# A cross-attention, self-attention and feed-forward kernel: transposed rotary queries and a reordered query stage

## The chip, the cores and the metric

The kernel runs on one core of a Trainium2 chip. The metric is the device time of one execution in microseconds, as the median of several. All times below are microseconds unless marked otherwise.

## What is computed

The input x is 64 batches of 32 tokens of width 512, and each batch has a context of 257 rows. Three blocks follow each other with residual sums. All of it is float32 in and out.

```
x = x + cross_attention(layernorm(x), context, seg)     # this case's change lies here
x = x + self_attention(layernorm(x))
x = x + feed_forward(layernorm(x))                      # weights and activations quantised

# cross_attention, with 16 heads of 128, latents of 192 (query) and 128 (key), rotary width 64
kv_c   = kv @ W_kvc
q_c    = q @ W_dq
q_nope = q_c @ W_uq;  q_rope = rope(q_c @ W_qr)
k_nope = kv_c @ W_uk; v = kv_c @ W_uv; k_rope = rope(kv_c @ W_kr)
scores = (q_nope . k_nope + q_rope . k_rope) / sqrt(192), masked to a window of segment ids
out    = softmax(scores) @ v @ W_o
```

## The kernel before

The 2048 tokens are 16 tiles of 128 tokens, or four batches each. Cross attention has two blocks, `query_stage` (line 218) and `key_stage` (line 629), with a barrier of all engines between them. Each engine's program is written out by hand in its order, and engines meet only in semaphores. In the tables POOL is GpSimd, DVE is VectorE, ACT is ScalarE, SP is the engine that issues every DMA.

**First part of the query stage, latent and weights.** For each tile DVE takes the statistics (`norm_stats`, `norm_var`), GpSimd raises the variance to the power −0.5 (line 357), and DVE subtracts the mean and scales (`norm_tile`, line 387). TensorE transposes the tile (`turn`, line 536), ScalarE copies the result, and TensorE multiplies it with the down weights `wdq` (`latent`, lines 550 and 552). The weights are the stationary operand there, so that the latent comes out already transposed. Its 192 rows need two groups of matmuls, the second padded from 64 to 128 by loading the same columns twice. ScalarE and DVE split the latent into a high and a low half, `qh` and `ql`, because the matmuls of the query part run in a reduced float32 and take three or five products for one. Between the tiles TensorE makes one of 16 value products, of the value weights with a head of the output weights (`value_product`, line 544), in full float32, and these are split likewise into `wvo`. Value product h comes two tiles after tile h. After the last tile and the last value product come eight weight products of the query and key up weights (`product`, line 574), four with 128 rows and four with 64. Their inputs lie in `stage` where the output weights lay, so `WuqT` is loaded once six value products are done and `WukT` once ten are. The raw rotary and key weights are loaded behind those and split after the last value product (lines 488 to 491 and 423 to 427).

**Second part, the queries.** Four chunks of four tiles. For a tile TensorE makes two groups of rotary queries, with tokens as rows and 512 of the 1024 rotary columns each (`rotary_queries`, five matmuls a group), four heads of plain queries for the whole chunk (`plain_queries`, with the latent's columns as rows and 512 tokens as columns), and then eight transposes of the rotated rotary queries (`rotary_turn`, line 615). DVE multiplies by cosine and sine (`rope`, lines 451 to 454, of 512, 256 and 256 elements), GpSimd adds the two products (line 366), and ScalarE copies plain and turned rotary queries out of PSUM (lines 515 and 521). SP stores plain queries to `qn_d` in halves of a chunk and rotary queries to `qr_d` tile by tile. Before the block ends SP waits until every store has landed:

```
    sp.wait_ge(qn_out[u], 16 * CH)
    sp.wait_ge(qr_out[u], 16 * TILES // 2)
```

**The key stage** goes through 64 batches, eight to a pass of its loop. SP loads for each batch the context, the plain and rotary queries and a piece of the feed-forward weights. ScalarE and GpSimd split the context (`context_high`, `context_low`) into `cxs`, then the queries. TensorE's first work is `latent_keys(0)` (line 1031), which waits for `cxl_s`, the low half of the first context. Behind it come the rotary keys, the transposes of the keys, and the latent scores (line 1054), which wait for the low half of the queries. The first two contexts are loaded in the query stage already.

**The end.** The feed-forward block handles tile after tile. For the last one TensorE makes the down product of tile 14 (line 1824), waits for the quantised hidden values of tile 15, transposes them (`turn_h`, line 1815) and makes the last down product (`down`).

## Time and profile before

| | us |
|---|---|
| median of three runs | 1341.43 |
| lowest, highest | 1340.7, 1343.11 |
| the profiled execution, its own time | 1343.84 |
| its span, first to last instruction | 1342.1 |
| granted TensorE clock, mean over the span | 0.983 |

The profile is one execution. A span is counted from its first instruction, and some 1.7 us of the execution's own time lie around it. An instruction's line is that of the kernel before. Where a timeline merges instructions of one line, xN is their count, and "[a <-b]" is the idle time of the engine ahead of them and what ended it. A full float32 matmul is recorded as two passes, so that four of them stand as x8. Times of matmuls overlap, since they are pipelined: what one costs in a row is the distance between starts. A granted clock of 1.00 is 2.4 GHz and 0.50 is 1.2 GHz.

### The profile page before, as it was taken

Reading aid. Unit: us, or ns where it says so; the run is one execution under the profiler, and the core shown is the slowest. Engines: PE = TensorE matmul, PEld = TensorE weight load, DVE = VectorE, ACT = ScalarE, POOL = GpSimd, SP = SyncE. Lnnn points to the kernel's source line nnn. Section 1 sums busy time; section 2 is a strip of 40 time slices with the busy share of each in tenths; the row PEclk is TensorE's granted clock in tenths of the full one; section 3 lists DMA queues with packets and bytes.
Section 4 is the critical chain, followed back from the end, with each engine's and each line's share of the span. In section 5 each row is a group of like instructions: output and inputs, shape, how many; then the busy total and the mean of one; then the engine's idle time right before and its main releaser. Section 6 shows DMA issues by size and latency. Waiting matters only on the chain. (4 is left out here: it accounts for less than half of the span.)

```text
span 1342.1 us, 25869 instructions
## 1 busy us (share of the span) xinstructions
PE 1274.8 (95%) x8368; PEld 1038.8 (77%) x8386; DVE 918.4 (68%) x2542; ACT 825.1 (61%) x1684; POOL 762.9 (57%) x593
## 2 busy tenths in 40 slices
PE   7989995899999999999999999979999998899998
PEld 6778884799999999999999999757878776444444
DVE  6543332766666666666666666569999998788884
ACT  3434444877777777777777777334545455566665
POOL 1123335987787787787787787224545555344442
PEclk9989996999999999999999999989999999999999
DMA  7624445444344344344344343451111110000000
GB/s 240 219 84 201 204 188 191 150 142 144 122 148 143 120 148 143 120 148 143 120 148 143 120 150 113 157 205 48 48 49 68 47 48 1 8 24 23 23 16 32
DMA packets 95768, 153.90 MB, mean 115 GB/s; under 512 B 9184, under 2 KB 67424, under 8 KB 93664
## 3 DMA queue, kind: packets, MB, share of 16 engines
q1 hardware_dynamic: 95712, 153.18, 34.3%
q8 instruction: 32, 0.52, 0.2%
q14 instruction: 24, 0.20, 0.1%
HBM read 119.60 MB, written 33.55 MB: 114 GB/s over the span
## 5 line engine op out<-in xcount | busy, mean ns | idle before, releaser
L1100 PE MATMUL ps<-wvo,yt 128*128 128x512 f32 x768 | 209.4, 410 | 1.6 <-DVE yt L845 1.6
L776 POOL TENSOR_TENSOR stage<-stage,rinv 128x1024 f32<-128x1024 f32 x64 | 121.2, 1894 | 122.2 <-ACT stage L953 114.7
L1100 PEld LDWEIGHTS ps<-wvo,yt 128*128 128x128 f32 x768 | 144.2, 188 | 34.5 <-DVE yt L845 2.0
L945 ACT ACTIVATE stage<-stage,nb 128x257 f32<-128x257 f32 x256 | 128.1, 503 | 54.8 <-DVE nb L859 54.8
L1547 PE MATMUL s_ps<-self_wqkv,s_xnt 128*128 128x512 f32 x576 | 144.1, 404 | 3.1 <-ACT s_xnt L1461 1.8
L759 POOL TENSOR_TENSOR cxs<-cx,cxs 128x1028 fp32r<-128x1028 f32 x64 | 140.6, 2197 | 0.9 <-ACT cxs L933 0.8
L1547 PEld LDWEIGHTS s_ps<-self_wqkv,s_xnt 128*128 128x128 f32 x576 | 107.5, 191 | 30.1 <-ACT self_wqkv L1518 1.8
L1054 PE MATMUL ps<-kvt,qn 128*128 128x256 f32 x768 | 128.9, 290 | 0.0
L836 DVE TENSOR_TENSOR pt<-ps,pt 128x512 fp32r<-128x512 f32 x128 | 88.3, 691 | 54.9 <-ACT pt L972 53.0
L1031 PE MATMUL ps<-cxs,wkvc 128*128 128x258 f32 x768 | 104.7, 286 | 12.0 <-POOL cxs L759 12.0
L859 DVE CUSTOM_DVE_ANT_0 stage<-ps,stage 128x256 f32<-128x256 f32 x256 | 109.8, 481 | 8.6 <-issue 8.6
L1695 POOL TENSOR_TENSOR f_hq<-f_h,negmagic 128x2048 bf16<-128x2048 f32 x15 | 54.0, 3599 | 96.9 <-ACT f_h L1796 96.9
L1031 PEld LDWEIGHTS ps<-cxs,wkvc 128*128 128x128 f32 x768 | 98.8, 193 | 12.3 <-POOL cxs L759 12.3
L1054 PEld LDWEIGHTS ps<-kvt,qn 128*128 128x128 f32 x768 | 105.4, 191 | 0.0
L366 POOL TENSOR_TENSOR ln_buf<-ln_buf 128x512 f32<-128x512 f32 x32 | 41.3, 1291 | 108.7 <-DVE ln_buf L454 108.7
L1091 PE MATMUL ps<-pt,kvr 128*128 128x512 f32 x384 | 99.9, 395 | 0.3 <-ACT pt L972 0.2
L770 POOL TENSOR_TENSOR qn<-stage,qn 128x512 fp32r<-128x512 f32 x64 | 83.0, 1297 | 5.2 <-ACT qn L938 0.2
L972 ACT CAST pt<-ps 128x512 fp32r<-128x512 f32 x128 | 75.4, 590 | 17.1 <-PE ps L1078 16.8
L958 ACT CAST kvr<-ps 128x512 fp32r<-128x512 f32 x64 | 37.6, 588 | 76.2 <-PE ps L1049 76.2
L827 DVE SCALAR_TENSOR_TENSOR kp<-ps,tk 128x256 f32<-128x256 f32 x64 | 31.2, 488 | 77.7 <-PE ps L1041 77.7
L772 POOL TENSOR_TENSOR qrt<-stage,qrt 64x512 fp32r<-64x512 f32 x64 | 82.4, 1288 | 0.4 <-ACT qrt L940 0.4
L515 ACT COPY stage<-ps_q 128x512 f32<-128x512 f32 x64 | 37.7, 588 | 71.4 <-PE ps_q L608 71.4
(216 smaller groups left out, 3258.9 us busy)
## 6 DMA issues: line engine op xcount, KB each, us to landing
cx<-in_ctxT SPq DMA_DIRECT2D x64, 514.0 KB, 4.3
qn_d<-stage SPq DMA_DIRECT2D x8, 2048.0 KB, 6.3
stage<-qn_d SPq DMA_DIRECT2D x128, 128.0 KB, 2.3
stage<-qr_d SPq DMA_DIRECT2D x128, 128.0 KB, 2.8
stage<-in_Wffn SPq DMA_DIRECT2D x64, 192.0 KB, 2.9
stage<-in_Wffn SPq DMA_DIRECT2D x16, 768.0 KB, 4.7
qr_d<-ln_buf SPq DMA_DIRECT2D x16, 512.0 KB, 4.7
ln_buf<-in_x SPq DMA_DIRECT2D x16, 256.0 KB, 4.1
```

The source lines that it names most:

```text
L759: pool.tensor_tensor(cxs[:, u, 1, :, 0:LK], cx[:, u, :].rearrange("p (c n) -> p c n", c=DC), cxs[:, u, 0, :, 0:LK].bitcast(F32), ALU.subtr ...
L770: pool.tensor_tensor(qn[:, u, 1, :], qn_l[:, u, :], qn[:, u, 0, :].bitcast(F32), ALU.subtract).then_inc(qnl_s, 1)
L772: pool.tensor_tensor(qrt[0:R, u, :], qr_l[0:R, u, :], qrt[0:R, u, :].bitcast(F32), ALU.subtract).then_inc(qrl_s, 1)
L776: pool.tensor_tensor(pr[:, u, :, 0:LM], pr[:, u, :, 0:LM], rinv[:, u, :].rearrange("p (a b) -> p a b", b=1).to_broadcast([P, 4, LM]), ALU. ...
L836: last = dve.tensor_tensor(pt[:, 1, k, :], (PT0, PT1)[k], pt[:, 0, k, :].bitcast(F32), ALU.subtract)
L859: last = dve.tensor_tensor_reduce(pr[:, u, g, 0:LM], S[:, g, :], mask[:, u, :], -XSCALE, pr[:, u, g, LM:LK], ALU.add, ALU.min, nb[:, u, g: ...
L945: last = act.activation(pr[:, u, g, :], pr[:, u, g, :], ACT.Exp, bias=nb[:, u, g:g + 1], scale=-1.0, accum_out=rsum[:, u, g:g + 1])
L1031: last = pe.matmul(KV[:, 0:LK + 1], wkvc[:, a, c, :], cxs[:, u, b, c, :], start=(i + c == 0), stop=(i == 2 and c == DC - 1))
L1054: pe.matmul(S[:, g, :], qn[:, u, a, g * P:(g + 1) * P], kvt[:, b, 0:LM], start=(i == 0), stop=False)
L1091: last = pe.matmul(OB, kvr[:, r, a, k, :], pt[:, b, k, :], start=(i == 0), stop=(i == 5))
L1100: last = pe.matmul(CB, yt[:, ty, b, k, :], wvo[:, a, head(k), :], start=(k + i == 0), stop=(k == H - 1 and i == 2))
L1547: last = pe.matmul(bank, xnt[:, a, c, :], wqkv[:, b, i, c, :], start=(k + c == 0), stop=(k + c == 2 + DC - 1))
```

## The change

In the first part of the query stage:

- The statistics run two tiles ahead. The subtraction of the mean goes to GpSimd (line 387 of the new kernel), and the scale by the inverse deviation is applied when ScalarE copies the latent out of PSUM (`latent_copy`).
- The down product is turned round: the token tile is stationary and `wdq`, 192 columns, moves. The latent comes out with tokens as rows, so `latent_turn` adds two transposes a tile.
- Value product h comes six tiles after tile h, and the last five are interleaved with the first five weight products, which have six banks of PSUM in place of four.
- The raw rotary and key weights are loaded early and split in tiles 4 to 8.

In the second part, the rotary queries are computed with rotary columns as rows and 512 tokens as columns, eight groups a chunk. The columns are sorted when the weights are split, so that rotation swaps halves of the partitions. `rotary_turn` and its copies are gone, GpSimd writes its sum into the buffer of the stores, and `qr_d` has another layout that is stored in four pieces of 32 partitions. The rotary tables are transposed on TensorE once.

Between the stages, the first context is split within the last chunk, and SP no longer waits for the last half chunk's stores. They are awaited in the key stage by SP ahead of its second pass, by GpSimd ahead of its first write over the plain queries' buffer, and by ScalarE at batch 3. The pieces of `stage` are dealt out anew for that. At the end, 24 and 6 transposes whose result nobody reads (`idle_turns`) stand before the last `turn_h` and the last `down`.

```diff
+                 lambda i: stage[:, 2048 * (2, 1, 0, 3)[i]:2048 * (2, 1, 0, 3)[i] + 2048],
...
+def idle_turns(pe, bank, ident, count):
+    for i in range(count):
+        pe.transpose(bank[:, (i % 4) * P:(i % 4 + 1) * P], ident, ident)
...
-        qr_d = nc.dram_tensor("qr_d", (P, B, 8 * LQ), F32).ap()
+        qr_d = nc.dram_tensor("qr_d", (R, 2, B, 8 * LQ), F32).ap()
...
+    area = sb("queries_or_context", [P, 4 * DC * (LK + 1)], F32R)
+    cxs = area.rearrange("p (u a c n) -> p u a c n", u=2, a=2, c=DC)
...
+    qr_st = ln_buf.rearrange("p (u b j q) -> p u b j q", u=2, b=16, j=4)
...
+                load_x(4)
+                sp.dma_start(wkvc_st, Wkvc.rearrange("p c n -> p (c n)")).then_inc(wraw_in, 16)
+                sp.dma_start(wkr_st, Wkr2).then_inc(wraw_in, 16)
+                load_x(5)
                 sp.dma_start(wuv_st[:], WuvT).then_inc(wuv_in, 16)
-                load_out(0)
-                load_out(2)
-                for t in range(4, TILES):
+                for t in range(6, TILES):
                     load_x(t)
...
+                    if t < 14:
+                        h = 2 * (t - 6)
+                        if h == 10:
+                            sp.wait_ge(wql_s, 4)
+                        load_out(h)
+                sp.wait_ge(prep_s, 6)
...
+                sp.wait_ge(set_s, 5)
+                sp.wait_ge(qt_s, TILES)
...
+                    for g in range(2):
+                        sp.wait_ge(qn_cp, 16 * c + 8 * (g + 1))
+                        sp.dma_start(qn_d[g, :, bass.ds(16 * c, 16), :], qn_st[:, g].rearrange("p b h q -> p b (h q)")).then_inc(qn_out[g], 16)
+                        sp.wait_ge(qr_sum, 8 * c + 4 * (g + 1))
+                        for i in range(4):
+                            a, w = i // 2, i % 2
+                            sp.dma_start(qr_d[HR * a:HR * a + HR, w, bass.ds(16 * c, 16), 128 * g:128 * g + 128],
+                                         qr_st[HR * i:HR * i + HR, g].rearrange("p b j q -> p b (j q)")).then_inc(qr_out[g], 16)
...
-                sp.wait_ge(k_in, 64)
+                sp.wait_ge(k_in, 48)
                 for u in range(2):
-                    sp.wait_ge(qn_out[u], 16 * CH)
-                    sp.wait_ge(qr_out[u], 16 * TILES // 2)
+                    sp.wait_ge(qn_out[u], 16 * (CH - u))
+                    sp.wait_ge(qr_out[u], 64 * (CH - u))
...
+                for t in range(TILES):
+                    i = t % 4
                     pool.wait_ge(ve_s, t + 1)
-                    pool.tensor_tensor(rstd[:], veps[:], power[:], ALU.pow).then_inc(rstd_s, 1)
+                    after(pool, xt_s, t - 1)
+                    pool.tensor_tensor(xn[:, t % 2, :], xt_in[:, i, :], mv[:, i, 0:1].to_broadcast([P, D]), ALU.subtract).then_inc(xn_s, 1)
+                    after(pool, qcc_s, t - 3)
+                    pool.tensor_tensor(rstd[:, i:i + 1], veps[:, i:i + 1], power[:], ALU.pow).then_inc(rstd_s, 1)
...
+                        if j % 4 == 0:
+                            after(pool, qr_out[j // 4], 64 * c)
+                        if isinstance(c, int) and c == CH - 1 and j == 4:
+                            pool.tensor_copy(cxs[:, 0, :, :, LK:LK + 1], ident[:, 0:2 * DC].rearrange("p (a c n) -> p a c n", a=2, n=1))
+                            pool.wait_ge(cxh_s, 1)
+                            pool.tensor_tensor(cxs[:, 0, 1, :, 0:LK], cx[:, 0, :].rearrange("p (c n) -> p c n", c=DC),
+                                               cxs[:, 0, 0, :, 0:LK].bitcast(F32), ALU.subtract).then_inc(cxl_s, 1)
+                        pool.tensor_tensor(qr_st[:, j // 4, :, j % 4, :], rc[:, j % 2, :].rearrange("p (b q) -> p b q", b=16),
+                                           rs_[:, j % 2, :].rearrange("p (b q) -> p b q", b=16), ALU.add).then_inc(qr_sum, 1)
...
+                for t in range(TILES):
+                    if t < TILES - 2:
+                        norm_stats(t + 2)
+                        norm_var(t + 2)
+                    if t >= 3:
+                        latent_low(t - 3)
+                    if 5 <= t < 9:
+                        raw_low(t - 5)
+                    if t >= VL + 2:
+                        value_low(t - VL - 2)
+                for t in range(TILES - 3, TILES):
+                    latent_low(t)
...
+                        after(dve, qr_sum, 8 * c + j - 1)
+                        bank = ps[:, 4 + j % 4, :].rearrange("p (b q) -> p b q", q=LQ)
...
+                        dve.tensor_tensor(rc[:, u, :].rearrange("p (b q) -> p b q", q=LQ), bank, tab(0, slice(0, P)), ALU.mult)
+                        dve.tensor_tensor(rs_[low, u, :].rearrange("p (b q) -> p b q", q=LQ), bank[high], tab(1, high), ALU.mult)
+                        dve.tensor_tensor(rs_[high, u, :].rearrange("p (b q) -> p b q", q=LQ), bank[low], tab(1, low),
                                           ALU.mult).then_inc(qr_read, 1)
...
+                def latent_copy(t):
+                    u = t % 2
+                    act.wait_ge(qc_s, t + 1)
+                    after(act, qt_s, t - 1)
+                    act.wait_ge(rstd_s, t + 1)
+                    scale = rstd[:, t % 4:t % 4 + 1]
+                    act.activation(qct[:, u, 0:QC], ps[:, 6 + u, 0:QC], ACT.Identity, scale=scale)
+                    act.activation(qct[:, u, QC:2 * P], ps[:, 6 + u, P:QC], ACT.Identity, scale=scale).then_inc(qcc_s, 1)
...
+                    for k in range(16):
+                        act.wait_ge(qn_done, 16 * c + k + 1)
+                        if isinstance(c, int) and c == CH - 1 and k == 4:
+                            act.wait_ge(cx_in[0], 16)
+                            act.copy(cxs[:, 0, 0, :, 0:LK], cx[:, 0, :].rearrange("p (c n) -> p c n", c=DC)).then_inc(cxh_s, 1)
...
+                def latent(t):
+                    u = t % 2
+                    pe.wait_ge(xtc_s, t + 1)
+                    after(pe, qcc_s, t - 1)
+                    for c in range(DC):
+                        last = pe.matmul(ps[:, 6 + u, 0:QC], xnt[:, u, c, :], wdq[:, c, :], start=(c == 0), stop=(c == DC - 1))
+                    last.then_inc(qc_s, 1)
+
+                def latent_turn(t):
+                    u = t % 2
+                    pe.wait_ge(qcc_s, t + 1)
+                    if t == 0:
+                        pe.wait_ge(set_s, 6)
+                    after(pe, ql_s, t - 1)
+                    for k in range(2):
+                        last = pe.transpose(ps[:, 2 + u, k * P:(k + 1) * P], qct[:, u, k * P:(k + 1) * P], ident[:])
+                    last.then_inc(qt_s, 1)
...
-                    after(pe, prepl_s, h - 1)
+                    if h >= 2:
+                        pe.wait_ge(prepl_s, value_place(h - 2) + 1)
...
+                        latent(t - 1)
+                    if t >= VL:
+                        value_product(t - VL)
+                latent_turn(TILES - 2)
+                latent(TILES - 1)
+                value_product(10)
+                latent_turn(TILES - 1)
 
                 def product(i):
                     what, g = items[i]
-                    after(pe, prepl_s, H + i - NBANK + 1)
+                    if i < 6:
+                        pe.wait_ge((ql_s, xtc_s, qcc_s)[i // 2], TILES - 1 + i % 2)
+                    else:
+                        pe.wait_ge(prepl_s, product_place(i - 6) + 1)
                     m0, m = (0, P) if what == "qn0" else (P, QC1)
...
+                for k in range(5):
+                    value_product(11 + k)
+                    if k == 0:
+                        pe.wait_ge(wuqk_in, 32)
+                    product(k)
+                for i in range(5, len(items)):
...
+                def rotary_queries(c, j):
+                    cols = slice(P * j, P * j + P)
+                    bank = ps[:, 4 + j % 4, :]
+                    after(pe, qr_read, 8 * c + j - 3)
+                    pe.matmul(bank, wqr0[:, 0, cols], qh[:, c, 0, :], start=True, stop=False)
+                    pe.matmul(bank, wqr0[:, 0, cols], ql[:, c, 0, :], start=False, stop=False)
+                    pe.matmul(bank, wqr0[:, 1, cols], qh[:, c, 0, :], start=False, stop=False)
+                    pe.matmul(bank, wqr1[:, cols], qh[:, c, 1, :], start=False, stop=False)
+                    pe.matmul(bank, wqr1[:, cols], ql[:, c, 1, :], start=False, stop=True).then_inc(qr_done, 1)
...
+                for c in range(CH):
                     for i in range(4):
...
                         for k in range(4 * i, 4 * i + 4):
                             plain_queries(c, k)
-                        rotary_turn(t)
...
+                        for j in range(2 * i, 2 * i + 2):
+                            rotary_queries(c, j)
...
+                for u in range(2):
+                    sp.wait_ge(qn_out[u], 16 * (TILES // 4))
+                    sp.wait_ge(qr_out[u], 64 * (TILES // 4))
...
-                context_low(0, 0)
...
+                pool.wait_ge(qn_out[1], 16 * (TILES // 4))
...
+                        if isinstance(p, int) and n == 3:
+                            for i in range(2):
+                                act.wait_ge(qr_out[i], 64 * (TILES // 4))
...
-                context_high(0, 16, 0)
...
+                idle_turns(pe, XT, identb, 24)
                 turn_h(TILES - 1)
+                idle_turns(pe, XT, identb, 6)
                 down(TILES - 1)
```

The order of TensorE at the end of the tiles, before. `ln_buf` holds the tokens, `cx` the down weights, `stage` and `wuv_st` the weights of a value product.

```order
L536 MATMUL ps_q<-ident,ln_buf 128x128 x4
L550 MATMUL ps_q<-ln_buf,cx 128x128 x4
L552 MATMUL ps_q<-ln_buf,cx 128x128 x4
L544 MATMUL ps_q<-stage,wuv_st 128x512
L550 MATMUL ps_q<-ln_buf,cx 128x128 x4
L552 MATMUL ps_q<-ln_buf,cx 128x128 x4
L544 MATMUL ps_q<-stage,wuv_st 128x512 x2
```

And now, at the same place. L609 are the tile's transposes, L627 those of the latent.

```order
L609 MATMUL ps_q<-ident,ln_buf 128x128 x4
L627 MATMUL ps_q<-ident,cx 128x128 x2
L617 MATMUL ps_q<-cx,ln_buf 128x192 x4
L636 MATMUL ps_q<-stage,wuv_st 128x512
L627 MATMUL ps_q<-ident,cx 128x128 x2
L617 MATMUL ps_q<-cx,ln_buf 128x192 x4
L636 MATMUL ps_q<-stage,wuv_st 128x512
```

The eight matmuls of 128 columns are four of 192, and two transposes of an earlier tile's latent stand ahead of them. The last value product of a full tile is the tenth in the new order and the fourteenth in the old.

The order of TensorE behind the last tile, before: L574 are the weight products.

```order
L550 MATMUL ps_q<-ln_buf,cx 128x128 x4
L552 MATMUL ps_q<-ln_buf,cx 128x128 x4
L544 MATMUL ps_q<-stage,wuv_st 128x512 x2
L574 MATMUL ps_q<-stage 128x128 x16
L574 MATMUL ps_q<-stage 64x128 x16
L593 MATMUL ps_q<-wqr,qh 128x512
```

And now, L666 being the weight products:

```order
L627 MATMUL ps_q<-ident,cx 128x128 x2
L636 MATMUL ps_q<-stage,wuv_st 128x512
L666 MATMUL ps_q<-stage 128x128 x4
L636 MATMUL ps_q<-stage,wuv_st 128x512
L666 MATMUL ps_q<-stage 128x128 x4
L636 MATMUL ps_q<-stage,wuv_st 128x512
L666 MATMUL ps_q<-stage 128x128 x4
L636 MATMUL ps_q<-stage,wuv_st 128x512
L666 MATMUL ps_q<-stage 128x128 x4
L636 MATMUL ps_q<-stage,wuv_st 128x512
L666 MATMUL ps_q<-stage 64x128 x16
L696 MATMUL ps_q<-queries_or_context,wn 128x512
```

Five value products are left there in place of two, and they alternate with the weight products. The first matmuls behind them are plain queries, no longer rotary ones.

The order of the loads on SP, before:

```order
L293 DMA ln_buf<-in_x 128x512 x2
L300 DMA cx<-in_Wdq 128x4x192
L301 DMA cx<-in_Wdq 128x4x64
L293 DMA ln_buf<-in_x 128x512 x2
L304 DMA wuv_st<-in_WuvT 128x2048
L296 DMA stage<-in_Wo 128x1024 x2
L293 DMA ln_buf<-in_x 128x512 x2
L296 DMA stage<-in_Wo 128x1024
```

And now:

```order
L321 DMA ln_buf<-in_x 128x512 x2
L328 DMA cx<-in_Wdq 128x768
L329 DMA cx<-in_tab_q 128x96
L321 DMA ln_buf<-in_x 128x512 x2
L332 DMA stage<-in_Wqr 128x1024
L333 DMA stage<-in_Wqr 64x1024
L334 DMA stage<-in_Wqr 64x1024
L321 DMA ln_buf<-in_x 128x512
L336 DMA stage<-in_Wkvc 128x512
L337 DMA stage<-in_Wkr 128x128
L321 DMA ln_buf<-in_x 128x512
L339 DMA wuv_st<-in_WuvT 128x2048
```

The rotary and key weights moved ahead of the value weights, and the output weights come one load a tile from tile 6 on.

## Rows read from the trace of the kernel before

**Rows 1.** The page, part 1: busy us, share of the span, instructions.

```profile
PE 1274.8 (95%) x8368; PEld 1038.8 (77%) x8386; DVE 918.4 (68%) x2542; ACT 825.1 (61%) x1684; POOL 762.9 (57%) x593
```

**Rows 2.** Windows: from:to, length, busy us (instructions) of each engine, granted clock, DMA share, GB/s.

```profile
14.00:16.00 2.00, 1.96 (x12) 1.13 (x11) 0.79 (x2) 0.38 (x2) 0.00 (x0) 1.00 1.03 410
20.00:40.00 20.00, 20.00 (x148) 16.84 (x147) 15.92 (x50) 9.52 (x20) 3.31 (x6) 1.00 0.68 232
60.00:80.00 20.00, 12.40 (x70) 11.09 (x71) 9.87 (x15) 7.57 (x13) 0.00 (x0) 0.83 0.28 84
74.00:76.00 2.00, 2.00 (x11) 2.00 (x10) 0.98 (x2) 0.58 (x1) 0.00 (x0) 0.50 0.00 0
206.00:208.00 2.00, 0.00 (x0) 0.00 (x0) 0.00 (x0) 0.00 (x0) 0.00 (x0) 0.73 0.93 393
1334.00:1336.00 2.00, 2.00 (x7) 0.64 (x5) 0.00 (x0) 0.29 (x1) 0.00 (x0) 0.50 0.00 0
```

**Rows 3.** Timeline of TensorE, one tile: start, length, idle before and releaser in brackets.

```profile
53.47 0.60 PE L536 MATMUL ps_q<-ident,ln_buf 128*128 128x128 f32 x4
53.91 1.06 PE L550 MATMUL ps_q<-ln_buf,cx 128*128 128x128 f32 x8
54.80 1.06 PE L552 MATMUL ps_q<-ln_buf,cx 128*128 128x128 f32 x8
55.70 1.02 PE L544 MATMUL ps_q<-stage,wuv_st 128*128 128x512 f32 x2
56.56 1.05 PE L550 MATMUL ps_q<-ln_buf,cx 128*128 128x128 f32 x8
```

**Rows 4.** Timeline of TensorE, end of the weights and first query matmul.

```profile
71.08 6.68 PE L574 MATMUL ps_q<-stage 128*64 128x128 f32 x32 [4.55 <-DVE wn L439]
79.19 0.47 PE L593 MATMUL ps_q<-wqr,qh 128*128 128x512 f32 x1 [1.43 <-issue]
```

**Rows 5.** Timeline of TensorE inside the query part.

```profile
84.75 0.39 PE L608 MATMUL ps_q<-ql,wn 128*128 128x512 f32 x1
...
86.12 1.03 PE L615 MATMUL ps_q<-ident,ln_buf 128*128 128x128 f32 x8
```

**Rows 6.** Timeline of all engines, from the queries to the key stage.

```profile
203.47 0.33 SPq L339 DMA_DIRECT2D qr_d<-ln_buf  x1
...
211.22 1.05 ACT L933 CAST cxs<-cx 128x1028 fp32r<-128x1028 f32 x1 [7.93 <-PEq L288]
...
213.99 0.62 ACT L938 CAST qn<-stage 128x512 fp32r<-128x512 f32 x1 [1.73 <-DMA stage<-qn_d]
...
214.58 2.95 PE L1031 MATMUL ps<-cxs,wkvc 128*128 128x258 f32 x12 [12.02 <-POOL cxs L759]
...
219.61 1.61 PE L1054 MATMUL ps<-kvt,qn 128*128 128x256 f32 x6
```

**Rows 7.** Timeline of TensorE, the last tile.

```profile
1326.64 3.62 PE L1824 MATMUL f_y<-wt,f_hqt 128*128 128x512 bf16 x15
1331.70 1.39 PE L1815 MATMUL f_ht<-stage,f_hq 128*128 128x128 bf16 x16 [1.45 <-DVE f_hq L1764]
1333.43 3.17 PE L1824 MATMUL f_y<-wt,f_hqt 128*128 128x512 bf16 x7 [0.34 <-ACT f_hqt L1774]
```

**Rows 8.** Timeline of DVE, statistics of tile 4.

```profile
15.21 0.69 DVE L375 BATCH_NORM_STATS2 stats<-ln_buf 128x6 f32<-128x512 f32 x1 [1.41 <-DMA ln_buf<-in_x]
```

**Rows 9.** One line: count, shortest, median and longest ns, first and last start.

```profile
L113 POOL TENSOR_TENSOR stage<-stage,negmagic x16: 1038/1042/1043, 1127.4 to 1312.4; 128x512 bf16<-128x512 f32 x16
```

**Rows 10.** Groups by line, 84 to 200 us: busy us, mean ns, idle before.

```profile
L366 POOL TENSOR_TENSOR ln_buf<-ln_buf 128x512 f32<-128x512 f32 x30 | 38.7, 1291 | 76.7 <-DVE ln_buf L454 76.7
...
L451 DVE TENSOR_TENSOR ln_buf<-ps_q,tq 128x512 f32<-128x512 f32 x31 | 21.5, 692 | 76.3 <-PE ps_q L597 51.5 <-POOL ln_buf L366 24.7
```

**Rows 11.** DMA issues of the page and the DMA view: count, KB each, us to landing.

```profile
qn_d<-stage SPq DMA_DIRECT2D x8, 2048.0 KB, 6.3
...
stage<-in_WukT SPq DMA_DIRECT2D x1, 1024.0 KB, 5.1
```

371 lines of the change are left out of this document (166 added, 205 removed).

## The prediction

> **What bounds the kernel now.** I read the page's busy shares first. TensorE is busy for 95% of the span [rows 1], so only two things can help: less TensorE work, or the removal of TensorE's few idle or half-clock stretches. Next I read the table of windows over the first 280 us, to find those stretches. In a window inside the weight and latent part TensorE has all 20 of 20 us. DVE has 15.9, ScalarE 9.5 and GpSimd 3.3. The window from 60 to 80 us has only 12.4 us of TensorE, at a granted clock of 0.83 [rows 2]. Then I read the timeline of TensorE through one tile of the first part, one tile of the query part, the join to the key stage, and the end.
>
> One tile of the first part is four transposes, eight and eight passes of the down product, and one value product, with no gap between them. The starts give 0.44 + 0.89 + 0.90 + 0.86 = 3.09 us [rows 3]. Behind that part lies a hole. TensorE has only the weight products left, waits for DVE 4.55 us, comes back at a granted clock of 0.50 (1.2 GHz, the lower of its two levels), and starts the queries at 79.19 us [rows 2, 4]. The query part is a full TensorE again, with 30 matmuls and eight transposes per tile [rows 5]. It ends at 202.56 us. Then TensorE stands 12.02 us until the first context's low half is there [rows 6]. At the very end the last down product runs at 0.50 again [rows 2, 7].
>
> **Part 1: latent and weights, to the first query matmul.** The four steps follow the new order.
>
> (a) Start. The five smaller weight loads now go ahead of the value weights. Before, tile 4 (counted from 0) was ready for its statistics at 15.21 us, after 3.93 MB had been asked for up to it, and the DMA moved 410 GB/s then [rows 8, 2]. In the new order 4.70 MB lie up to tile 6, which is 0.77 MB more, or 1.9 us: 17.1 us. Statistics and variance take 0.7 + 0.5 us. The subtraction on GpSimd isn't in the trace. The nearest rows are 1.04 us for 512 elements with a broadcast operand [rows 9] and 1.29 us for two full operands [rows 10]. I take 1.1, since the new one has a broadcast operand too. Tile 6, the first with a value product, so starts on TensorE at 19.5 us.
>
> (b) Ten tiles, 6 to 15. The four transposes stay (0.44) and so does a value product (0.86). The down product becomes 4 matmuls of 192 columns, in 8 passes. A pass of 128 columns takes 0.112 us and one of 512 takes 0.43 [rows 3], so 192 columns lie between 0.165 (on that line) and 0.22 (twice the shorter). I take 0.165, because the two known widths leave almost no fixed part: 1.32 us. The two new transposes of the latent are 0.22. The sum is 2.84 us a tile, against 3.09. The other engines must keep up. The window holds 6.5 tiles: ScalarE 9.5/6.5 = 1.5 us, plus two short scaled copies in place of none, at most 0.4 us each; DVE 2.5 less the removed normalisation; GpSimd 0.5 plus the 1.1 [rows 2]. All stay under 2.84, ScalarE and DVE by about half a microsecond. The added wait is that of the latent's transposes for ScalarE's copy. In the order below, a value product and the next tile's four transposes (1.30 us) lie in between, which covers a copy and its hand-overs of about 1 us. If that cover went, the value product would stand behind the wait. So tile 15 ends at 19.5 + 28.4 = 47.9 us.
>
> (c) The second up-weight load still needs the tenth value product, now the last thing of tile 15. Its landing took 5.1 us [rows 11]: 53.0 us. TensorE has 3.3 us of work meanwhile and idles some 1.9 us. This is a new stall. Nothing else is late behind it, since the rotary and key weights are converted long before.
>
> (d) Four value products at 0.86 and eight weight products. Four of these took 6.68 us at 0.50, hence 0.84 each at full clock [rows 2, 4]; the wider half I put at 0.95. That is 3.4 + 7.2 = 10.6 us. ScalarE's and DVE's 0.6 and 0.7 us for each of the twelve hide behind them, but for the last, with its wait of 1.43 us [rows 4]. The queries start at 53.0 + 10.6 + 1.4 = 65.0 us instead of 79.19: **−14.2 us**. Bounds: −17 if the stall of (c) vanishes and tile 6 starts 1 us earlier, −10 if each of the ten tiles loses 0.4 us to the new waits.
>
> **Part 2: the queries.** Six matmuls take 86.12 − 84.75 = 1.37 us, so one takes 0.228 [rows 5]. Their number stays 480: between 108.7 and 109.4 us, I take 108.9. The 128 transposes go. Before, the part took 202.56 − 79.19 = 123.4 us, so this is **−14.5 us**. The covers: for two rotary groups DVE now has six operations of 512 elements, four of them on half the partitions, and the trace's one of that width is 0.69 us [rows 10]. That makes 4.1 us, plus 2.6 us on GpSimd beside it, in the 6.8 us that TensorE needs for 30 matmuls. Four banks lie in between. ScalarE keeps 16 copies and loses eight. The first context's split goes into the last chunk: 1.05 us on ScalarE and the rest of the 3.36 us up to TensorE's start on GpSimd [rows 6]. Both have more idle time than that in a half chunk. On SP's queue a half chunk of 13.6 us carries one store of 2 MB (6.3 us to landing [rows 11]) and 1 MB in four stores. If this cover fails, DVE becomes the bound; I put the worst at −12.
>
> **Part 3: the join.** Call TensorE's end E. Before, the key stage began at E+8.66 (ScalarE's first cast), TensorE at E+12.02 and its latent scores at E+17.05 [rows 6]. Now the last two rotary groups leave DVE at about E+3.0 and GpSimd at E+4.4. SP then issues four stores. One took 0.33 us [rows 6], and I allow up to twice that, so the stage ends at E+6.9. It no longer waits for the landing. The context is already split, so TensorE starts at once: 5.0 us sooner. But the scores need the queries too. Their first cast began 2.8 us behind the start of the stage, and then come 0.62 + 1.29 us [rows 6, 10], so they are ready at E+11.6 if the loads find the DMA free. The four stores hold it for 2.6 us at 410 GB/s, some 0.7 to 1 us past the loads' issue. I take **−4.3 us**, with bounds −5.0 (no delay) and −1. The clock does not change this: it fell already in the window from 206 us, some E+5 [rows 2], and so TensorE comes back at 1.2 GHz either way.
>
> At this place a rule speaks against the change. The new store of rotary queries is read from 32 partitions, the old one from 128, and the old one is the only one in the trace. The Trainium skill (page SBUF — State Buffer, section on the DMA port swizzle) says that bandwidth goes by how many of the 16 ports the partitions reach, that 32 partitions in a row reach eight, and that such transfers were measured at 189 GB/s at 1 MiB. By that each of the four would take 1.4 us and not 0.64, and this term would be about −1.5. No row of the trace shows a transfer from 32 partitions.
>
> **Part 4: the end.** Between the down product of tile 14 and the last transposes TensorE waited 1.45 us, and behind them the last 16 matmuls took 5.23 us, against 3.62 for the 16 before [rows 7]. The 24 idle transposes fill that wait. The 16 real ones took 1.39 us in two halves with a wait between, so 24 take 2.1 us at most, and without the wait I put them at 1.5: they delay the real ones by next to nothing. Six more, 0.35 us, fit the 0.34 us before the down product. If the clock then stays up, this is **−1.5 us**; bounds −1.7 and +0.6, the latter with the clock down all the same.
>
> Sum: −14.2 − 14.5 − 4.3 − 1.5 = −34.5 us. The profiled execution took 1343.84 us (span 1342.1), which becomes 1309.3. The median of the runs shown is 2.4 us lower, 1341.43, so I forecast **1306.9 us**.
>
> **The rivals.**
> A. The preparation loses part of its gain. TensorE's idle 1.9 us of step (c) could drop the clock, as the 4.55 us did before, where products then ran at 0.50 [rows 2, 4]; of the 6.68 us that four products took there, half was lost: 3.3 us. Or the ten tiles run at 3.1 us each, another 2.6 us. For it: the weight splits come on top of DVE's and ScalarE's work in tiles 4 to 8. Against: the wait is less than half as long as the one ahead of those products. 1310 to 1313 us.
> B. The last stores hold back the query loads, because a store from 32 partitions runs at half the rate of one from 128: their 1 MB then takes 5.1 us and not 2.6, and the loads land some 3 us later. The decider is the time from the issue of the four stores to their landing. 1309.8 us.
> C. The change doesn't do what it says at the ends: the idle turns leave the clock at 0.50 and the early split only moves the wait to the queries. Then parts 3 and 4 give 1 us together: 1311.7 us.
> D. Slower. The 32-partition stores become the bound of the query part, as ScalarE and GpSimd wait for a landed store before they refill its buffer. A half chunk would have to grow from 13.6 us to 13.6 + (34.5 + 2.7)/8 = 18.3 us to be slower by 0.2%. With 2 MB at 410 GB/s (5.1 us) four stores would have 13.2 us, so the point is 3.3 us each, or 79 GB/s. At 4 us each the half chunk takes 21.1 us and the kernel 1367 us. Against it: 410 GB/s with all partitions, so it needs a fivefold loss of rate.
>
> **How the numbers follow.** Forecast 0.60, A 0.20, B 0.10, C 0.05, D 0.03, and 0.02 for what I haven't seen, half of it no change and half slower. The range takes the bounds of the parts: −17 − 14.5 − 5 − 1.7 = −38 at one end, and −10 − 12 − 1 + 0 = −23 at the other, so 1303 to 1318.5 us. It holds A, B and C. All but D and the last case are faster by over 0.2%, about what a measurement of this kernel can tell from no change: faster 0.95, same 0.01, slower 0.04.
>
> **What would show it.** Step by step: value products starting near 21 us; a tile period of 2.84 us; one wait of about 2 us for the second up weights at full clock; the first query matmul at 65 us; no gap in 109 us; TensorE at E+7 and the latent scores at E+12.7; the last 16 matmuls in 3.6 us. I am wrong if the tiles run at 3 us or more, if DVE or GpSimd hold a rotary group, if a landed store is waited for within the query part, or if the key stage's loop of eight batches changes its period.

## The result, and the profile after

| | before | after |
|---|---|---|
| median, measured together | 1341.8 | 1322.14 |
| lowest, highest of four | 1340.7, 1343.11 | 1321.2, 1323.77 |
| ratio of the medians, 95% interval | | 0.9854, 0.9837 to 0.9872 |
| the profiled execution, its span | 1343.84, 1342.1 | 1321.21, 1319.4 |
| granted TensorE clock, mean over the span | 0.983 | 0.987 |

The kernel is 19.7 us faster. I had forecast 1306.9 us with a range up to 1318.5, so 15.2 us of the gain are missing, and the result lies outside the range. Between the two profiled executions the difference is 22.6 us, where the sum had 34.5: there 11.9 us are missing. The other 3.3 us are the spread of executions: the profiled one before lay 2.4 us above the median that I used, and the one after lies 0.9 below its own.

The windows of the kernel after, with the columns of [rows 2]: from and to, length, busy us and instructions of PE, PEld, DVE, ACT and POOL, granted clock, DMA share, GB/s.

```profile
14.00:16.00 2.00, 1.72 (x12) 1.62 (x12) 1.44 (x7) 1.05 (x4) 1.73 (x3) 1.00 0.99 407
20.00:40.00 20.00, 16.25 (x91) 12.55 (x90) 15.99 (x46) 12.35 (x33) 11.22 (x14) 1.00 0.67 241
28.00:33.00 5.00, 1.75 (x11) 1.51 (x11) 4.81 (x13) 1.96 (x6) 3.59 (x4) 1.00 0.01 2
60.00:80.00 20.00, 18.57 (x105) 14.62 (x104) 10.94 (x17) 9.44 (x17) 0.15 (x1) 1.00 0.07 25
1312.00:1314.00 2.00, 2.00 (x11) 0.88 (x9) 0.00 (x0) 0.27 (x1) 0.00 (x0) 1.00 0.00 0
```

Two holes of [rows 2] are gone: from 60 to 80 us TensorE works for 18.57 us at full clock, where it had 12.40 at 0.83, and the last matmuls run at full clock too. But the stretch from 20 to 40 us, which was full before, now lacks 3.75 us of TensorE. The third row has it: from 28 to 33 us TensorE works for 1.75 us of 5, and DVE for 4.81. DVE is the bound there, which the forecast did not have. DMA is idle in it, since SP's queue waits too, for the low parts of the raw weights.

The timeline of TensorE in these tiles, and then the start of the queries. Its columns are start, length, engine, line and operation, and in brackets the idle time before and its releaser.

```profile
23.45 1.02 PE L636 MATMUL ps_q<-stage,wuv_st 128*128 128x512 f32 x2
...
28.71 0.41 PE L627 MATMUL ps_q<-ident,cx 128*128 128x128 f32 x2 [0.92 <-DVE ql L430]
28.95 1.47 PE L617 MATMUL ps_q<-cx,ln_buf 128*128 128x192 f32 x8
32.96 1.10 PE L636 MATMUL ps_q<-stage,wuv_st 128*128 128x512 f32 x2 [2.54 <-DVE wvo L450]
...
50.52 1.02 PE L636 MATMUL ps_q<-stage,wuv_st 128*128 128x512 f32 x2
...
53.33 1.02 PE L636 MATMUL ps_q<-stage,wuv_st 128*128 128x512 f32 x2
...
59.22 1.16 PE L666 MATMUL ps_q<-stage 128*128 128x128 f32 x8 [0.16 <-DMA stage<-in_WukT]
...
71.57 0.47 PE L696 MATMUL ps_q<-queries_or_context,wn 128*128 128x512 f32 x1 [1.43 <-issue]
```

Late in the part the tile period is 53.33 − 50.52 = 2.81 us, as worked out. From value product 0 (23.45) to 9 (53.33), however, nine periods take 29.88 us and not 25.4. Of the lost 4.5 us, 3.8 lie between value products 1 and 2 (26.33 to 32.96 us), where TensorE waits twice for DVE, 0.92 and 2.54 us. The other 0.7 us are spread over the periods around them. The next view is DVE's timeline, the low parts of the raw weights in tiles 5 to 8:

```profile
21.18 1.96 DVE L437 TENSOR_TENSOR wqr<-stage,wqr 128x512 fp32r<-128x512 f32 x2
24.66 1.86 DVE L440 TENSOR_TENSOR wqr<-stage,wqr 64x512 fp32r<-64x512 f32 x2
28.49 1.35 DVE L442 TENSOR_TENSOR wkvc<-stage,wkvc 128x512 fp32r<-128x512 f32 x1
31.26 0.95 DVE L445 TENSOR_TENSOR wkr<-stage,wkr 128x128 fp32r<-128x128 f32 x1
```

The same operations in the kernel before, which made them behind the tile loop with GpSimd idle:

```profile
67.03 0.69 DVE L423 TENSOR_TENSOR wkvc<-stage,wkvc 128x512 fp32r<-128x512 f32 x1 [4.42 <-ACT wqr L491]
67.64 1.22 DVE L425 TENSOR_TENSOR wqr<-stage,wqr 128x1024 fp32r<-128x1024 f32 x1
68.78 0.28 DVE L426 TENSOR_TENSOR wkr<-stage,wkr 128x128 fp32r<-128x128 f32 x1
69.08 1.22 DVE L427 TENSOR_TENSOR wqr<-stage,wqr 64x1024 fp32r<-64x1024 f32 x1
```

Together 3.4 us have become 6.1. The smallest shows it best: 0.28 us became 0.95.

The query part goes from 71.57 to E = 182.52 us and takes 110.95 us. The join of the kernel after, as timelines of GpSimd, SP's queue, TensorE and ScalarE:

```profile
185.70 1.26 POOL L404 TENSOR_TENSOR ln_buf<-wuv_st 128x512 f32<-128x512 f32 x1 [0.86 <-DVE wuv_st L502]
...
187.24 3.10 SPq L366 DMA_DIRECT2D qr_d<-ln_buf  x4
191.11 1.88 SPq L792 DMA_DIRECT2D stage<-qn_d  x2
...
191.14 2.92 PE L1114 MATMUL ps<-queries_or_context,wkvc 128*128 128x258 f32 x12 [8.62 <-PEq L316]
...
194.88 0.62 ACT L1019 CAST qn<-stage 128x512 fp32r<-128x512 f32 x1 [14.05 <-DMA stage<-qn_d]
...
196.91 1.65 PE L1137 MATMUL ps<-kvt,qn 128*128 128x256 f32 x6 [0.57 <-POOL qn L852]
```

TensorE restarts at E+8.62 and not E+7. GpSimd's last sum ends at E+4.4, as worked out. SP begins its issues 0.28 us later, is busy with them for 3.10 us where the forecast allowed 2.5, and TensorE follows 0.80 us behind their end. The four issues one by one, as count, shortest, median and longest in ns:

```profile
L366 SPq DMA_DIRECT2D qr_d<-ln_buf x4: 315/558/1102, 187.2 to 189.2; - x4
```

The first two take 315 and 333 ns, like the one in the kernel before; the third takes 782 and the fourth 1102. The rest of the 3.10 us are the gaps between them. The latent scores come at E+14.4 and not E+12.7, which is that same delay: from the restart to the scores it is 5.8 us, and the forecast had 5.7.

At the end, the answer to [rows 7]:

```profile
1304.62 3.62 PE L1907 MATMUL f_y<-wt,f_hqt 128*128 128x512 bf16 x15
1308.08 1.50 PE L165 MATMUL f_xt<-stage 128*128 128x128 bf16 x24
1309.69 1.38 PE L1898 MATMUL f_ht<-stage,f_hq 128*128 128x128 bf16 x16
1310.90 0.50 PE L165 MATMUL f_xt<-stage 128*128 128x128 bf16 x6
1311.64 3.40 PE L1907 MATMUL f_y<-wt,f_hqt 128*128 128x512 bf16 x15 [0.24 <-ACT f_hqt L1857]
```

Here the forecast held: the 24 idle transposes take 1.50 us, and the last product takes 3.4 us at full clock.

### The profile page after: what moved, and what is told of

It reads as the page before. It is cut to its first block and busy times, and to the rows that moved or that the text cites. A ratio compares the mean times of both kernels' runs of the same rounds, so it can differ in the third digit from the quotient of the medians.

```text
span 1319.4 us, 25295 instructions
## 1 busy us (share of the span) xinstructions
PE 1257.2 (95%) x8175; PEld 1019.1 (77%) x8194; DVE 937.6 (71%) x2531; ACT 815.0 (62%) x1687; POOL 780.4 (59%) x609
## 5 line engine op out<-in xcount | busy, mean ns | idle before, releaser
L1183 PEld LDWEIGHTS ps<-wvo,yt 128*128 128x128 f32 x768 | 144.2, 188 | 34.5 <-DVE yt L926 2.0
L841 POOL TENSOR_TENSOR queries_or_context<-cx,queries_or_context 128x1028 fp32r<-128x1028 f32 x63 | 138.1, 2192 | 0.1
L1114 PE MATMUL ps<-queries_or_context,wkvc 128*128 128x258 f32 x768 | 104.5, 286 | 8.6 <-PEq L316 8.6
L1114 PEld LDWEIGHTS ps<-queries_or_context,wkvc 128*128 128x128 f32 x768 | 98.6, 192 | 9.0 <-issue 9.0
L404 POOL TENSOR_TENSOR ln_buf<-wuv_st 128x512 f32<-128x512 f32 x32 | 41.4, 1294 | 91.0 <-DVE wuv_st L502 91.0
```

The lines of the kernel that those rows point to most:

```text
L841: pool.tensor_tensor(cxs[:, u, 1, :, 0:LK], cx[:, u, :].rearrange("p (c n) -> p c n", c=DC), cxs[:, u, 0, :, 0:LK].bitcast(F32), ALU.subtr ...
L1114: last = pe.matmul(KV[:, 0:LK + 1], wkvc[:, a, c, :], cxs[:, u, b, c, :], start=(i + c == 0), stop=(i == 2 and c == DC - 1))
L1183: last = pe.matmul(CB, yt[:, ty, b, k, :], wvo[:, a, head(k), :], start=(k + i == 0), stop=(k == H - 1 and i == 2))
```

## The experiments

A place in time is given from each kernel's own trace; "the part" is the query part. The medians, all against the kernel before:

| run | median | ratio, 95% interval |
|---|---|---|
| e2_mean_on_dve | 1322.34 | 0.9849, 0.9832 to 0.9865 |
| e3_splits_spread | 1320.52 | 0.9837, 0.982 to 0.9853 |
| e6_no_idle_turns | 1323.25 | 0.9858, 0.984 to 0.9876 |
| e7_late_stores | 1321.74 | 0.985, 0.9833 to 0.9868 |
| e9_splits_early | 1319.67 | 0.9836, 0.9817 to 0.9856 |
| e10_stores_after_batch3 | 1317.54 | 0.9809, 0.9794 to 0.9824 |
| e11_early_and_latent_first | 1319.37 | 0.9826, 0.9811 to 0.9841 |
| e12_best | 1314.63 | 0.9787, 0.9773 to 0.98 |
| e14_early_and_late_stores | 1314.24 | 0.9798, 0.9783 to 0.9812 |
| e16_padded | 1311.91 | 0.9771, 0.9758 to 0.9784 |
| e17_own_tensor_both | 1313.82 | 0.9778, 0.9765 to 0.9791 |

The kernel before was measured again beside each group of runs, with medians of 1341.8 to 1342.7 us, so two rows of different groups compare to about 1 us. The other six, e1 (1319.56 us), e4 (1403.53), e5 (1324.39), e8 (1322.61), e13 (1335.29) and e15 (1320.13), were executed once. They are read by their traces.

### The stall of the first part

**e1_no_splits.**

```
-                        for d, r, h in zip(grouped(wqr0[:, 1, :]), halves(wqr0_st), grouped(wqr0[:, 0, :])):
-                            last = dve.tensor_tensor(d, r, h.bitcast(F32), ALU.subtract)
+                        last = dve.memset(wqr0[:, 1, :].bitcast(F32), 0.0)
...
```

> The changed kernel, but DVE's low parts of the raw weights (line 437 to 445, 6.1 us of DVE in tiles 5 to 8 of the changed kernel) are left out: four fills with zeros stand in their place, so the low parts of these weights don't count in the result. Theory (the splits make DVE late, and TensorE then waits for value product 2's bank and for the latent's low part): the two waits of 0.92 and 2.54 us at tiles 7 and 8 go, the tile period there falls to about 2.85 us, and the first query matmul comes at 66.5 to 68 us instead of 71.6. Rival (ScalarE's casts of the raw weights or the late loads of x make the wait): the waits stay within 0.5 us, and the queries start at 71 to 71.6 us.

Measured: the waits for DVE shrink to 0.38 and 0.23 us, and the nine periods from value product 0 to 9 take 51.45 − 25.02 = 26.43 us instead of 29.88. So the splits make most of the stall, 3.45 of 4.5 us. The fills that stand in their place still take DVE 2.5 us, and a part of the rest may be theirs. The queries start at 69.65 us, between the two expectations. In this execution the x of tile 6 was there 1.6 us later (value product 0 at 25.02 us).

**e2_mean_on_dve.**

```
-                    pool.tensor_tensor(xn[:, t % 2, :], xt_in[:, i, :], mv[:, i, 0:1].to_broadcast([P, D]), ALU.subtract).then_inc(xn_s, 1)
...
+                    dve.tensor_scalar(xn[:, t % 2, :], xt_in[:, t % 4, :], mv[:, t % 4, 0:1], None, ALU.subtract).then_inc(xn_s, 1)
```

> The changed kernel, with the subtraction of the mean back on DVE; GpSimd keeps only the power. Theory (contention: GpSimd's subtraction, which reads SBUF for 1 us in each tile, doubles DVE's splits with two SBUF operands): the six split operations take 3.4 us together again and not 6.1, the power 0.55 us and not 1.0; DVE has 0.3 to 0.6 us more of its own in each tile, so the queries start between 68 and 71 us. Rival (the durations go by the operands' layout, not by the neighbour): the splits still take about 6 us, DVE is later still, and the queries start at 72 us or later.

Measured, DVE's timeline of this run:

```profile
21.82 1.27 DVE L437 TENSOR_TENSOR wqr<-stage,wqr 128x512 fp32r<-128x512 f32 x2
25.27 1.29 DVE L440 TENSOR_TENSOR wqr<-stage,wqr 64x512 fp32r<-64x512 f32 x2
28.50 0.67 DVE L442 TENSOR_TENSOR wkvc<-stage,wkvc 128x512 fp32r<-128x512 f32 x1
30.99 0.27 DVE L445 TENSOR_TENSOR wkr<-stage,wkr 128x128 fp32r<-128x128 f32 x1
```

3.5 us again, so the neighbour on GpSimd made them slow. In the kernel after, the subtraction there ran from 31.03 to 32.07 us, and the split that started at 31.26 ended at 32.21, which is 0.14 us behind it. Alone it takes 0.27 or 0.28, so it can't have run freely while the subtraction lasted. The Trainium skill (page SBUF — State Buffer, section "Who interferes with whom") says that a DVE instruction with two inputs in SBUF and a GpSimd instruction that reads SBUF exclude each other, and that whichever issues first blocks the other fully; by that rule, the traces agree. But nothing is won: DVE has 0.48 us more in every tile, TensorE still waits 1.58 us at value product 2, the nine periods take 29.69 us, and the queries start at 71.93 us, outside my 68 to 71. GpSimd's power took 0.72 us in these tiles, and not the 0.55 that I expected.

**e3_splits_spread.** One of the six operations in each tile. The last output weights are loaded two tiles later, for which SP and two more engines wait for six operations in place of four.

```
-                    if 5 <= t < 9:
-                        raw_low(t - 5)
                     if t >= VL + 2:
                         value_low(t - VL - 2)
+                    if 5 <= t < 11:
+                        raw_low(t - 5)
...
```

> The changed kernel, with the six split operations spread over tiles 5 to 10, one in each, behind the value product's low part instead of ahead of it, and the last three pairs of Wo loaded two tiles later. Theory (the stall is one of order and of a burst of work on DVE): same total duration of the splits, some 5 to 6 us, but no wait of TensorE above 0.5 us at tiles 7 and 8, the queries start at 67 to 68.5 us, the kernel 3 to 4 us faster than the changed one. Rival (DVE is short of time over the whole of tiles 5 to 15): the same time is lost in several waits of 0.3 to 0.6 us, start at 70.5 to 71.6 us.

Measured: queries at 69.73 us. The wait at value product 2 halves to 1.20 us. A new one of 0.86 us comes at 42.96, since the load of x for tile 14 stands on SP's queue behind the wait for the raw weights. Neither expectation is met. The nine periods take 27.99 us, 2.6 above the 25.4: spreading the burst won less than half of the loss, and beside value products DVE is still short of time.

**e9_splits_early.**

```
-                    if 5 <= t < 9:
-                        raw_low(t - 5)
+                    if 3 <= t < 7:
+                        raw_low(t - 3)
...
-                    if 4 <= t < 8:
-                        raw_high(t - 4)
+                    if 2 <= t < 6:
+                        raw_high(t - 2)
```

> The changed kernel with the raw weights' high and low parts made two tiles earlier (ScalarE in tiles 2 to 5, DVE in 3 to 6), where both engines wait for x from DMA. Theory (only the pile of splits on top of value_low in tiles 7 and 8 stalls TensorE): from the first value product to the tenth 26 to 27 us instead of 29.9, no wait over 0.5 us, queries start at 68 to 69 us, kernel 3 us faster than the changed one. Rival (DVE's later statistics of tiles 6 and 7 delay the start as much as is gained): VP0 1.5 us or more later than in the changed kernel (25 us), gain under 1.5 us.

Measured, TensorE's timeline of this run, first and tenth value product and the start of the queries:

```profile
24.42 1.02 PE L636 MATMUL ps_q<-stage,wuv_st 128*128 128x512 f32 x2
...
49.90 1.02 PE L636 MATMUL ps_q<-stage,wuv_st 128*128 128x512 f32 x2
...
68.24 0.47 PE L696 MATMUL ps_q<-queries_or_context,wn 128*128 128x512 f32 x1 [1.44 <-issue]
```

25.48 us, or nine periods of 2.83: the stall is gone. The splits are as slow as ever (1.89, 1.85, 1.35 and 0.95 us), but they now stand ahead of the value products' own splits, where DVE waited for x. Value product 0 comes 1.0 us later, and the queries start 3.3 us sooner.

**e11_early_and_latent_first.** As e9, and on TensorE:

```
+                    if t >= 1:
+                        latent(t - 1)
                     if t >= 2:
                         latent_turn(t - 2)
-                    if t >= 1:
-                        latent(t - 1)
```

> As the run with the splits two tiles earlier, and TensorE's order within a tile changed: the down product ahead of the transposes of the latent. Theory (in the first tiles, which have no value product, TensorE waits 0.3 to 1.2 us for the latent's copy, and the down product can cover it): no wait ahead of the latent's transposes, value product 0 at 23 to 23.5 us instead of 24.4, queries start 1 us sooner, near 67.2 us. Rival (the loads of x bound those tiles): value product 0 at 24.2 us or later, no gain, or a new wait in later tiles because ScalarE and DVE get the latent 1.3 us later.

Measured: value product 0 at 23.66 us, 0.8 sooner than in e9, and a new wait of 1.20 us for DVE at value product 2. Queries at 68.71 us: no gain. This is the new wait that the rival named.

### The join

**e7_late_stores** and **e8_two_queues.**

```
                         sp.wait_ge(qr_sum, 8 * c + 4 * (g + 1))
+                        if last:
+                            break
...
+                        if isinstance(p, int) and n == 1:
+                            for i in range(4):
+                                LATE["store"](sp, i)
```

`LATE["store"](sp, i)` issues one of the four. The second piece stands in the key stage's `load`, behind the second batch's loads, and is e7's alone. In e8 SP issues stores 0 and 1 at the old place and ScalarE, behind its last copy, 2 and 3.

> The changed kernel, but the last half chunk's four rotary stores are issued in the key stage, behind the loads for the first two batches. Theory (SP's four issues of 0.78 us each hold the barrier, and the whole join with it): the key stage begins at E+5.0 to 5.5 instead of E+8.6, the latent scores at E+11 instead of E+14.4, the kernel 3.0 to 3.5 us faster than the changed one. Rival (the issues only hide a wait for the clock or for data, such as the first context's scores, DVE's tables or the loads' landing): barrier earlier, but scores at E+13 or later, gain under 1.5 us.

> The changed kernel with two of the last four rotary stores issued by ScalarE in place of SP. Theory (a store of this form costs its queue about 0.78 us of issue): the key stage begins at E+6.9 to 7.1, 1.6 us sooner than in the changed kernel, and latent scores at E+12.9. Rival (what is limited is shared, as the DMA rings' writing of descriptors, not SP): issue durations double to 1.5 us on both, and the stage begins at E+8.2 or later.

Measured in e7: restart at E+4.92, latent scores at E+9.93, 4.5 us sooner. And yet the first out product (line 1183 of the kernel after, the key stage's first product with `wvo`) starts at E+69.4, against E+69.9, and the median is 0.4 us lower. That place has a spread of its own: in nine traces with the restart at E+8.6 it lies between E+69.6 and E+70.8. The gain was given back within the next batches. SP's queue and TensorE of e7:

```profile
192.96 4.01 SPq L278 DMA_DIRECT2D qr_d<-ln_buf  x4
197.01 0.59 SPq L800 DMA_DIRECT2D cx<-in_ctxT  x1
...
207.34 0.70 PE L1159 MATMUL ps<-kps,fold 128*128 128x256 f32 x2 [2.12 <-ACT kps L1057]
```

The four stores now delay the third batch's loads by 4.01 us. TensorE waits 2.12 us at 207 us, and the granted clock, which had come back to 1.00 at 202 us, falls again (0.84 and 0.73 in the next two stretches of 4 us). In e8 two stores take SP 0.85 us and ScalarE 0.94, beside each other. That is neither the theory's 0.78 us for each nor the rival's 1.5, and the restart comes at E+5.97, sooner than both had it. But the two query loads issued next then take SP 2.40 us, against 0.84 in e7, where no store stands ahead of them, and the scores come at E+13.6. So a store has no fixed issue time: what was saved on the stores was paid at the issues behind them. What limits these isn't shown.

**e10_stores_after_batch3.** The same, behind the query loads of the fourth batch. Against e7:

```
-                        if isinstance(p, int) and n == 1:
+                        if isinstance(p, int) and n == 3:
```

> As the run with the last four rotary stores in the key stage, but behind the query loads of the fourth batch, where SP's queue waits for 4 us anyway. Theory (their 4.0 us on SP ahead of the third batch's loads made TensorE wait 2.1 us and drop its clock again near 206 us, and gave the join's gain back): TensorE restarts at E+4.9, latent scores at E+10, no second fall of the clock, first out product at E+65 to 66.5 instead of E+69.9, kernel 3.5 to 4.5 us faster than the changed one. Rival (the first three batches are bound by other things, such as DVE's and ScalarE's work on cold pipelines, whatever SP does): first out product at E+69 or later, gain under 1 us.

Measured: restart E+4.92, scores E+9.92, first out product E+66.2, median 1317.54, 4.6 us below the kernel after. So the four issues held the join by 3.7 us: 3.10 us of SP, and 0.6 of hand-overs around them. Where the four are put decides whether it is a gain.

**e14_early_and_late_stores** and **e12_best** (e9 with e10, and e11 with e10).

> The splits two tiles earlier and the last rotary stores behind the fourth batch's loads, with TensorE's order within a tile as in the changed kernel. Theory (putting the down product ahead of the latent's transposes gained nothing, since it brought its own wait of 1.20 us at value product 2): same as the kernel with all three within 0.5 us, median 1314 to 1315 us. Rival (that order does help by its 0.7 us earlier value product 0): 1 us slower or more than the one with all three.

> All three together: splits two tiles earlier, the down product ahead of the latent's transposes, the last rotary stores behind the fourth batch's loads. If each keeps its own gain (3.3, 1.0 and 4.0 us), the kernel comes to 1313 to 1315 us median, 7 to 9 us below the changed one and 0.9785 to 0.980 of the kernel before; if the third only moves a wait, 1317 to 1318.5 us.

Measured: queries at 68.52 and 68.50 us, medians 1314.24 and 1314.63 us. The gains of e9 and e10 (2.5 and 4.6 us by their medians) add up to within 1 us, and e11's order is worth nothing.

### The pitch of the query matmuls

The part took 110.95 us and not 108.9. In the trace the starts of directly following matmuls are 230.6 ns apart (448 of them), against 227.0 before (424). Over 480 that is 1.7 us. I tried four causes. The first cuts the stores to one batch in sixteen while the part runs; the full stores follow behind it.

**e4_tiny_stores**, **e5_layout** and **e13_broken_runs**, one piece of each:

```
-                        sp.dma_start(qn_d[g, :, bass.ds(16 * c, 16), :], qn_st[:, g].rearrange("p b h q -> p b (h q)")).then_inc(qn_out[g], 16)
+                        sp.dma_start(qn_d[g, :, bass.ds(16 * c, 1), :], qn_st[:, g, 0:1].rearrange("p b h q -> p b (h q)")).then_inc(qn_out[g], 16)
...
-    qh = area[:, 0:2 * TILES * P].rearrange("p (c k n) -> p c k n", c=CH, k=2)
+    qh = area[:, 0:2 * TILES * P].rearrange("p (k c n) -> p c k n", c=CH, k=2)
...
+                    if j % 2 == 0:
+                        for i in range(8):
+                            pe.transpose(bank[:, (i % 4) * P:(i % 4 + 1) * P], ident[:], ident[:])
```

> The changed kernel with the queries' stores cut to one batch in sixteen while the query part runs; all the full stores follow behind it, from what the staging buffers then hold, so the queries stored are not those computed, and the join grows by some 25 to 30 us. Only the query part is read. Theory (the DMA's traffic into and out of SBUF slows TensorE's reads): the pitch of its matmuls falls from 230.6 ns to the 227.1 ns of the kernel before, the part from 111.0 to 109.3 us. Rival (the new place of the latent in SBUF, or the order of matmuls, sets it): the pitch stays at 230 to 231 ns.

> The changed kernel with the latent's high and low parts laid out as in the kernel before (the two blocks of the latent outermost, 8 KB apart, and not the chunk); since the context's split would overwrite them there, it comes behind the last query matmul. Theory (the operands' addresses in SBUF set the pitch): the pitch of the query part's matmuls falls from 230.6 to about 227.1 ns, the part from 111.0 to 109.3 us. Rival (neither addresses nor traffic, but something else in the program, as the runs of waits or how the matmuls' instructions are fetched): it stays within 230 to 231 ns.

> The changed kernel with eight idle transposes of the identity ahead of every second rotary group, into the bank that the group then overwrites, as the kernel before had eight real transposes per tile. Theory (TensorE's matmuls of 512 columns run at 227.1 ns only as long as the run of them is broken every 30, so the long unbroken run costs 3.6 ns each): the pitch between matmuls that follow each other directly falls to 227 to 228 ns, while the part grows by 16 times 0.8 to 1.0 us. Rival (something else, so far unnamed): it stays at 230 to 231 ns.

Measured: 230.7, 230.7 and 230.4 ns. All three theories fall: it is not the traffic of the DMA, not the order of the latent's blocks, and not the length of the unbroken run.

**e15_own_tensor.**

```
-    qh = area[:, 0:2 * TILES * P].rearrange("p (c k n) -> p c k n", c=CH, k=2)
+    qh = sb("qh", [P, 2, CH, 4 * P], F32R).rearrange("p k c n -> p c k n")
...
```

> The changed kernel with the query latent in a tensor of its own, laid out and placed as in the kernel before, and the first context's split back at the start of the key stage, as it was before. It asks two things. (1) The pitch of the query matmuls: if where the latent lies in SBUF sets it, 227.1 ns; if not, 230 to 231 ns, and the cause stays open. (2) The worth of the early split by itself: the key stage still begins at E+8.6; if ScalarE's and GpSimd's share of the split (3.36 us in the kernel before) decides, TensorE restarts at E+12.0 and not at E+8.6, but the latent scores come at E+15.5 to 17.5 instead of E+14.4, since the queries' conversion stands behind the split on both engines; if the queries' landing decides, they stay at E+14.4 to 15.

Measured: 226.7 ns, and the part 109.09 us. So it is where things lie. In the kernel before and here, `qh` takes 16384 bytes per partition. The shared tensor has 4128 elements, 16512 bytes, and moves every buffer behind it by 128 bytes. The second question has an answer too. Without the early split TensorE restarts at E+11.7 and the scores come at E+16.7, 2.3 us later. But the clock is back at 1.00 by E+19 and not by E+22.7, and the first out product starts at E+69.5, no later than in the nine traces with that restart. So the early split gains nothing at that place. The traces show the clock back later with it, which is the likely reason; no run separates the two.

**e16_padded** and **e17_own_tensor_both**, each with e9's and e10's edits.

```
-    area = sb("queries_or_context", [P, 4 * DC * (LK + 1)], F32R)
+    area = sb("queries_or_context", [P, 4160], F32R)
...
```

This is e16's; e17 has e15's.

> The changed kernel with three edits: the splits two tiles earlier, the last rotary stores behind the fourth batch's loads, and the tensor shared by the latent and the context made 32 elements (128 bytes) longer per partition, 4160 for 4128, so that it and every buffer allocated behind it begin at a multiple of 256 bytes, as they did in the kernel before. Theory (the 128 bytes by which the shared tensor moves the buffers behind it are what slows the query matmuls): pitch 226.7 to 227.1 ns, query part 109.1 us, median 1312 to 1313 us, 2 us below the kernel with the first two edits alone. Rival (the latent's own tensor, or the order of the two stages' buffers, sets it): pitch 230.7 ns, part 111.0 us, median 1314 to 1315 us.

> The same two edits, with the latent in a tensor of its own and the first context's split back in the key stage, instead of the longer shared tensor. The query part takes 109.1 us. Theory (with the barrier at E+4.6, the split is worth its 3 us of TensorE's restart, but little of the first out product's time): TensorE restarts at E+8, latent scores at E+11 to 13, first out product at E+66 to 68, median 1312 to 1314 us. Rival (the early split decides once the barrier is gone): first out product at E+69, median 1315 us or more.

Measured: 226.7 ns in both, the part 109.09 and 109.05 us. The same matmul by its line, durations as least/median/greatest in ns, first of the kernel before:

```profile
L605 PE MATMUL ps_q<-ql,wn x64: 389/389/389, 81.8 to 200.6; 128*128 128x512 f32 x64
```

The kernel after:

```profile
L697 PE MATMUL ps_q<-ql,wn x64: 388/392/397, 71.9 to 179.1; 128*128 128x512 f32 x64
```

And e16:

```profile
L708 PE MATMUL ps_q<-ql,wn x64: 389/389/397, 69.4 to 174.9; 128*128 128x512 f32 x64
```

128 bytes of padding do it, with the shared tensor otherwise as it was: with the buffers behind it where they lay in the kernel before (e15, e17) or 256 bytes further (e16) the pitch is 226.7 ns, and with them 128 bytes further it is 230.6. More places weren't tried, so that it goes by multiples of 256 bytes is my reading, and which operand matters is open, as is whether its own place counts or its distance from another. e16 has the lowest median, 1311.91 us, 10.2 us below the kernel after. Against e14 it is 2.3 us, with intervals that just touch; the traces carry that step. One of its five runs took 1316.05 us, and that is the profiled one; in it the clock fell once more near 1110 us, where the feed-forward block starts: it was granted 0.76 and 0.81 in two stretches of 4 us, where e14 has 1.00. In e17 TensorE restarts at E+8.3 and the latent scores come at E+13.3, in e16 at E+4.9 and E+9.9. Yet the first out product comes at E+66.2 in e17 and at E+66.3 in e16: the early split is worth nothing there either.

### The end

**e6_no_idle_turns.**

```
-                idle_turns(pe, XT, identb, 24)
                 turn_h(TILES - 1)
-                idle_turns(pe, XT, identb, 6)
                 down(TILES - 1)
```

> The changed kernel without the 24 and 6 idle transposes ahead of the last tile's. Theory (they keep TensorE's clock up): the granted clock of the last stretch falls to 0.50, the last 16 matmuls take 5.2 us again and not 3.4, and the kernel is 1.4 to 1.8 us slower than the changed one, median near 1323.8 us. Rival (the last stretch's clock goes by something else, as its place in time): last 16 matmuls 3.4 us all the same, no difference.

Measured, the last tile of this run:

```profile
1305.14 3.62 PE L1907 MATMUL f_y<-wt,f_hqt 128*128 128x512 bf16 x16
1310.20 1.38 PE L1898 MATMUL f_ht<-stage,f_hq 128*128 128x128 bf16 x16 [1.45 <-DVE f_hq L1847]
1311.93 5.31 PE L1907 MATMUL f_y<-wt,f_hqt 128*128 128x512 bf16 x16 [0.35 <-ACT f_hqt L1857]
```

From the start of the down product of tile 14 to the end of the last matmul it is 12.10 us here and 10.42 in the kernel after: 1.7 us for thirty idle transposes. The medians differ by 1.1 us, with overlapping intervals; the traces carry it.

## Why the prediction was wrong

The profiled execution should have been 1309.3 us and was 1321.21: 11.9 us are missing. In the order of the trace:

- **Part 1, first query matmul at 71.57 us, forecast 65.0: 6.6 us missing.** Step (b) failed, with "All stay under 2.84, ScalarE and DVE by about half a microsecond". It took means over a window of the kernel before, in which none of the raw weights' splits lay. In tiles 5 to 8 they come on top, and nearly twice as long beside the new work on GpSimd (6.1 us for 3.4). That is 4.5 us: e9 brings all of it back by moving the splits, at the price of 1.0 us at the start, e1 3.45 of it by leaving them out, and e2 shows the length. Rival A named the pile of splits, with 2.6 us at 0.20, and so too small and too unlikely. Step (a) is 1.5 us off: tile 6 started at 20.99 us and not 19.5. Its x had landed at 17.71 against 17.1, and in the tiles ahead of it, which have no value product to cover the latent's copy, TensorE waited for ScalarE or DVE, 0.28 us each time and once 0.45. Tile 6 has such a wait too, of 0.28 us, and from the landing to the queries it was 12.35 us and not 12.0, which is the rest. The pass of 192 columns was right and so was the landing (4.8 us for 5.1), and the clock stayed at 1.00, so A's other half did not come.
- **Part 2, 110.95 us, forecast 108.9: 2.0 us missing.** The transposes' removal and the covers were right. The pitch was not: I took it as given that a matmul costs what it cost before, and a tensor of another length had moved its operands (e15, e16).
- **Part 3, −2.7 us at the latent scores, forecast −4.3, and −1.9 at the first out product: 2.4 us missing.** "SP then issues four stores. One took 0.33 us, and I allow up to twice that" was the step: it let the stage end with the issues, at E+6.9. They took 3.10 us and not 2.5, the third and fourth being slower than the first two, and the 0.28 and 0.80 us of hand-overs on both sides stood at nothing. That is the 1.6 us at the scores, and e10 shows what hung on the issues, 3.7 us. Rival B's mechanism is there as well. From 188 to 191 us, with little but these stores under way, the DMA moved 185 to 206 GB/s at a share of 0.81 to 0.94, half of the 407 of the first window above. ScalarE's first cast began 3.8 us behind the stage's start and not 2.8, which is the 0.7 to 1 us that the forecast had allowed; with the stores out of the way (e7) the scores come 5.0 us behind the restart and not 5.8. The Trainium skill (page SBUF — State Buffer, section on the DMA port swizzle), as quoted in the prediction, has 189 GB/s for 32 partitions. By that rule, the trace agrees, though the stores' rows are short too, and the two weren't separated. "The clock does not change this" was wrong for what follows the scores: the clock came back 12.6 us after the restart in the kernel before and 14.0 in the one after, so an earlier start did not bring it back as much earlier. The 0.8 us between the scores and the first out product agree with that, but they are no more than that place's spread (E+69.6 to E+70.8).
- **Part 4, −1.6 us, forecast −1.5**: right in size and in cause (e6).
- The last store landed 1 us later after its issue (3.4 us against 2.4). Its cause was not sought.

Rival D did not come. Of rival C, the idle turns' half did not come (e6), and the other half came in part: the early split brought TensorE's restart forward but not the first out product (e15, e17). The range failed because its bound of −10 us for part 1 allowed 0.4 us a tile for "the new waits", and nothing for an engine that becomes the bound for three tiles, and because the pitch in part 2 and the hand-overs in part 3 had no doubt at all.

## What to carry to other kernels

Before calling an engine's slack enough, add up its work tile by tile with what the change moves into them, and look at what its new neighbour reads: a DVE operation with two operands in SBUF took 0.95 us beside GpSimd, and 0.28 alone. Count the issues on the queue that a barrier waits for, don't take the time of a lone one for each of several in a row, and put what is moved off the queue where it waits anyway: 3.7 us won at the barrier were lost again within a few batches in the one place (e7) and kept in the other (e10). When a buffer changes its length, look at where that puts what lies behind it, and read the pitch of the matmuls again: here 128 bytes cost 1.9 us.

## What was unexpected in the hardware

- A float32 matmul of 512 columns had a pitch of 226.7 to 227.0 ns with the buffers where they lay in the kernel before or 256 bytes further (before, e15, e16, e17), and of 230.4 to 230.7 with them 128 bytes further (after, e4, e5, e13).
- TensorE's clock came back to full 7.3, 12.6 or 14.0 us after its restart at the join (e15, before, after). The earliest restart of the three, at E+8.6, had the longest way. Seven more traces with that restart have 14 to 16 us, and e17, which like e15 has no early split, 7.5. In e8, e11 and e12 the clock was full some 3.4 us after the restart, fell again within 4 us, and was back for good at E+18.5 to E+23.
- Issues of the same store on one queue in a row took 0.32, 0.33, 0.78 and 1.10 us.
- The rate of the DMA with the new stores was 203 to 206 GB/s at a share of 0.93 to 0.94, where the loads of x reached 407 at 0.99.
